# An audio block's attention: softmax sums and differences taken for two groups at once, products with v over the four quarters of the array, and the causal mask written by ACT

## The chip, the cores and the metric

The kernel runs on one core of one Trainium2 chip. The metric is the device time of one execution in microseconds (us), the median of several runs. The engines are called by the profile's names: PE (matrix products and transposes into PSUM), DVE (vector), ACT (activations), POOL (general), and SP, which only issues DMAs here. Each works through its own list in order. They meet at semaphores.

## The reference

The input is 64 sequences of 750 samples. Each gives 10 patches of 128 samples, so there are 640 tokens of width 512, with 8 heads. What matters here is the attention and what it feeds:

```python
h = patches @ W.T + b                                   # 640 x 512
x = layernorm(h);  q, k = x @ wq.T, x @ wk.T            # 1024 wide each
v = x @ wv.T
# each head is split in two halves: 16 score matrices of 10 x 10 per sequence
attn = softmax(q k^T / sqrt(dh) + causal)
attn = attn[:, :8] - attn[:, 8:] * lmbda                # the difference of two softmaxes
o = attn @ v;  o = o * rsqrt(mean(o*o over 8) + eps) * (1 - L_INIT)
h = h + o @ wo.T
# then h = h + ternary(w_proj) . relu(ternary(w_fc) . layernorm(h))^2
# ternary(w): sign(w) * mean|w| where |w| > 0.7 mean|w|, else 0
```

## The kernel before

The program is one list of instructions for each engine, written by hand in Python functions (`audio_block`); order and waits are fixed when it is built. No scheduler moves anything.

**Groups.** Six sequences make a group of 60 tokens, so there are `NG` = 11 groups, the last with 40 tokens. Two groups make a tile T (T = 0 to 5). A round g of the attention works on group g:

- PE, `scores(g)`: one product of an identity with the mask (bf16, 512 columns) writes the mask, -1e30 where a key may not be seen, into the PSUM bank `s_acc[g % 2]`. Then 16 products of 64 x 64 quarters of the array add q times k. For g >= 2 it waits until DVE has read this bank's scores of round g - 2 (`d_rdy`).
- DVE, `minus_max(g)`: a maximum (`mx`), then scores minus maximum into the buffer `e[g % 3]` (`d_rdy`).
- ACT, `exps(g)`: the exponential in place (`e_rdy`).
- DVE, `sums(g)`: the sums over keys (`ssum`), a reciprocal (`sinv`) and the factor of the second softmax (`ratio`, `rat_rdy`). It is called one round later: `sums(g - 1)` stands in round g.
- POOL, `combine(g)`: e times ratio, then the difference into `a` (`a_rdy`).
- PE, `transpose_a(T)` and `apply(T)`: four transposes, then 16 products with v into the two banks of `o_ps` (one for each group of the tile), after ACT has copied the transposes to `ats` (`scale_keys(T)`). `output(T)` on ACT takes the result out.

**Other work in the rounds.** The q and k of groups 6 to 10 are still being computed. PE (`project`) fills a ring of three banks; ACT drains the q banks into `qt`, DVE the k banks into `kt`, and a bank is filled again only when its reader is done. `scores(6)` is the first that needs this second half, so ahead of it PE waits until every q and k of the half is drained. ACT also takes the signs and absolute sums of the feed-forward weights in the rounds: `sign_fc`/`abs_fc` (1280 elements) in rounds 0 to 2, then `sign_proj`/`abs_proj` (512 elements) from round 3 on.

**After the rounds** PE runs through transposes of o, the product with wo (`project_out`), transposes of z and the feed-forward products. ACT's functions there include `z_row`, `z_hi` and the `rel` of the first feed-forward block.

The loop that sets PE's order in the rounds:

```python
for g in range(NG):
    scores(g)
    project(fill[g], fill[g + 1])
    if g >= 4 and g % 2 == 0:
        transpose_a((g - 4) // 2)
    ...
    if g >= 5 and g % 2 == 1:
        apply((g - 5) // 2)
```

Of the kernel before, what the change touches and what calls it, by code (L numbers as in the profile page):

```python
# [39 lines left out]
P = 128  # L40
# [27 lines left out]
HALF_G = (6, NG - 6)  # L68
FFN_TILES = ((0, 3), (3, TT))
# [7 lines left out]
PROJ_DVE = {k + 7: k for k in range(HC)}  # L77
QK_ORDER = [c for j in range(NPAIR) for c in (j, NPAIR + j)]
# [8 lines left out]
def audio_block(nc, w_pos, xw, b, lam, wqkv, wo, w_fc, w_proj, out):  # L87
    with ExitStack() as ctx:
# [53 lines left out]
        ratio = at("ratio", [P, 3, NHP], F32, region(48))  # L142
# [47 lines left out]
        rw = region(18432)  # L190
# [54 lines left out]
        kv_ev = sem("kv_ev")  # L245
        s_mm, d_rdy, e_rdy, rat_rdy, a_rdy = sem("s_mm"), sem("d_rdy"), sem("e_rdy"), sem("rat_rdy"), sem("a_rdy")
# [94 lines left out]
        def _(pool):  # L341
# [43 lines left out]
            def combine(g):  # L385
                T, i = divmod(g, 2)
                n_key = live(g)
                eg, ag = e[g % 3][:, :, 0:n_key], a[T % 2]
                if T >= 2 and i == 0:
                    pool.wait_ge(at_mm, T - 1)  # L390
                pool.wait_ge(rat_rdy, g + 1)
                link(pool.tensor_tensor(eg[:, NHP:, :], eg[:, NHP:, :],  # L392
                                        ratio[:, g % 3, :].unsqueeze(2).to_broadcast([P, NHP, n_key]), ALU.mult))
                pool.tensor_tensor(ag[:, :, i, 0:n_key], eg[:, NHP:, :], eg[:, 0:NHP, :], ALU.add).then_inc(a_rdy, 1)
# [60 lines left out]
        def _(act):  # L455
# [25 lines left out]
            def sign_proj(c):  # L481
                act.wait_ge(ld_proj[c // 5], 16)
                act.activation(qproj[:, c, :], proj_raw[:, c, :], ACT.Sign).then_inc(sgnp_rdy, 1)

            def abs_proj(c):
                act.wait_ge(sgnp_rdy, c + 1)
                act.activation(proj_raw[:, c, :], proj_raw[:, c, :], ACT.Abs,
                               accum_out=part[:, 1, c:c + 1]).then_inc(abs_rdy, 1)
# [94 lines left out]
            for g in range(NG):  # L583
# [21 lines left out]
            sign_proj(6)  # L605
# [17 lines left out]
            z_root(0)
            abs_proj(9)
# [31 lines left out]
        def _(dve):  # L656
# [92 lines left out]
            def minus_max(g):  # L749
# [479 lines left out]
```

## Time and profile before

| what | value |
|---|---|
| median of 3 runs | 152.15 us (151.87 to 152.55) |
| the profiled execution's own time | 152.61 us |
| its span (first to last instruction) | 150.8 us |
| busy: PE, DVE, ACT, POOL | 141.2, 106.8, 82.4, 60.3 us |
| granted TensorE clock | 1.000 over the span |
| the chain that ended last | PE 67%, DVE 21%, ACT 7% of the span |

The rounds of the attention lie between 44 and 79 us. A busy share is an average over stages with different limits, so a stage has to be read by its own rows. Busy PE time counts the pipelined end of each product, and products overlap. An instruction's duration on ACT or DVE is also longer than the distance to the next one on that engine, by about 0.1 us.

### The profile page before, as it was taken

To read this page: it belongs to the slowest core of one execution; us is meant where nothing else is said; L and a number is where in the kernel's file an instruction comes from. 1 tells how busy PE (TensorE), PEld (TensorE's weight loads), DVE (VectorE), ACT (ScalarE), POOL (GpSimd) and SP (SyncE) were. 2 spreads that over 40 slices of the span, in tenths; PEclk is the share of its full clock that TensorE was granted. 3 is DMA by queue.
4 is the path that set the end of the run, shared out by engine and by line. 5 is a ranking of instruction groups with operands and counts; after the bars stand their busy time and mean duration, and the time that the engine had idled before them with its cause. 6 is when DMAs were issued, how large, how long until landed. Compare 5 with 4: busy or idle time off the path is not lost.

```text
span 150.8 us, 3362 instructions
## 1 busy us (share of the span) xinstructions
PE 141.2 (94%) x1311; PEld 110.6 (73%) x1317; DVE 106.8 (71%) x228; ACT 82.4 (55%) x177; POOL 60.3 (40%) x85
## 2 busy tenths in 40 slices
PE   7999998999999998899887999998999899999992
PEld 6659998998868877777876877885475766644481
DVE  0189825736678999799999999957988999420131
ACT  3202333348895978968797775744598744410000
POOL 7800000059500345333332707993567994330000
DMA  5799999539400000000000000000000000011112
GB/s 181 225 418 417 410 372 423 219 69 431 205 0 4 0 7 0 4 0 4 0 7 0 0 0 2 4 0 0 0 4 0 0 2 0 4 70 70 70 70 70
DMA packets 3903, 14.18 MB, mean 94 GB/s; under 512 B 560, under 2 KB 816, under 8 KB 3504
## 3 DMA queue, kind: packets, MB, share of 16 engines
q1 hardware_dynamic: 3888, 13.98, 24.2%
q8 instruction: 10, 0.16, 0.4%
q14 instruction: 5, 0.04, 0.1%
HBM read 12.67 MB, written 1.31 MB: 93 GB/s over the span
## 4 chain that ended last, share of the span: by engine, by line
PE 67%; DVE 21%; ACT 7%; issue 2%; POOL 1%; DVEq 0%; POOLq 0%
PE bank L944 45%; PE o_ps L944 17%; DVE e L756 4%; DVE mx L753 4%; DVE ssum L761 3%; ACT qt L513 2%; PE bank L1072 2%; PE bank L1088 1%; DVE kt L734 1%; DVE squ L903 1%; DVE ms L769 1%; DVE v L737 1%; DVE sinv L762 1%; PE o_ps L964 1%; DVE ztl L802 1%
## 5 line engine op out<-in xcount | busy, mean ns | idle before, releaser
L447 POOL TENSOR_TENSOR gl<-squ,gh 128x384 f16<-128x384 f32 (+1 forms) x20 | 18.8, 956 | 11.7 <-ACT gh L581 11.7
L944 PE MATMUL bank<-zth,qfc 128*128 128x256 f16 (+2 forms) x84 | 22.2, 293 | 1.1 <-DVE ztl L802 1.0
L944 PE MATMUL bank<-ztl,qfc 128*128 128x256 f16 (+2 forms) x84 | 22.3, 293 | 0.0
L944 PE MATMUL o_ps<-qproj,gh 128*128 128x512 f16 (+1 forms) x60 | 19.6, 344 | 0.0
L944 PE MATMUL o_ps<-qproj,gl 128*128 128x512 f16 (+1 forms) x60 | 19.5, 344 | 0.0
L944 PE MATMUL bank<-wc,wqkv_s 128*128 128x129 f32 x160 | 19.3, 274 | 0.0
L944 PEld LDWEIGHTS bank<-wc,wqkv_s 128*128 128x128 f32 x160 | 18.7, 191 | 0.6 <-issue 0.5
L392 POOL TENSOR_TENSOR e<-e,ratio 128x240 f32<-128x240 f32 (+1 forms) x11 | 6.3, 576 | 29.6 <-DVE ratio L763 29.6
L640 ACT ACTIVATE rel<-bank 128x384 f32<-128x384 f32 (+1 forms) x20 | 8.7, 435 | 10.5 <-PE bank L944 10.5
L492 ACT ACTIVATE mt<-bank 128x258 f32<-128x258 f32 x10 | 3.9, 388 | 18.3 <-PE bank L944 18.3
L944 PE MATMUL bank<-kt,qt 64*60 64x60 f32 (+1 forms) x352 | 11.7, 217 | 1.5 <-issue 0.8
L911 DVE SCALAR_TENSOR_TENSOR orow<-o_ps,sout,h 128x512 f32<-128x512 f32 (+1 forms) x6 | 4.0, 660 | 12.9 <-PE o_ps L944 12.9
L944 PEld LDWEIGHTS bank<-zth,qfc 128*128 128x128 f16 x84 | 8.2, 98 | 5.8 <-DVE ztl L802 1.7
L944 PE MATMUL bank<-ph,mh 128*128 128x360 f32 (+1 forms) x32 | 11.5, 360 | 0.9 <-ACT qt L513 0.4
L903 DVE SCALAR_TENSOR_TENSOR squ<-bank,rel 128x384 f32<-128x384 f32 (+1 forms) x20 | 9.7, 484 | 3.6 <-ACT rel L640 3.3
L944 PEld LDWEIGHTS bank<-kt,qt 64*60 64x60 f32 (+1 forms) x352 | 10.3, 130 | 2.7 <-issue 2.7
L407 POOL CAST wo_h<-wo_s 128x512 fp32r<-128x512 f32 x4 | 2.4, 613 | 24.1 <-PE bank L944 24.1
L533 ACT ACTIVATE e<-e,rq 128x480 f32<-128x480 f32 (+1 forms) x11 | 7.5, 683 | 5.6 <-DVE e L756 5.5
L944 PEld LDWEIGHTS bank<-ztl,qfc 128*128 128x128 f16 x84 | 8.2, 98 | 3.1
L944 PE MATMUL bank<-pl,mh 128*128 128x360 f32 (+1 forms) x32 | 10.1, 316 | 0.0
L944 PE MATMUL bank<-ph,ml 128*128 128x360 f32 (+1 forms) x32 | 10.1, 314 | 0.0
L944 PEld LDWEIGHTS o_ps<-qproj,gh 128*128 128x128 f16 x60 | 5.9, 98 | 4.6 <-DVE qproj L747 0.5
(150 smaller groups left out, 342.3 us busy)
## 6 DMA issues: line engine op xcount, KB each, us to landing
wqkv_s<-wqkv SPq DMA_DIRECT2D x10, 512.0 KB, 10.5
fc_raw<-w_fc SPq DMA_DIRECT2D x4, 640.0 KB, 8.4
proj_raw<-w_proj SPq DMA_DIRECT2D x2, 1280.0 KB, 7.6
wo_s<-wo SPq DMA_DIRECT2D x1, 1024.0 KB, 16.5
out<-orow SPq DMA_DIRECT2D x4, 256.0 KB, 2.0
pt_wcol<-xw SPq DMA_DIRECT2D x1, 576.0 KB, 3.7
wpos<-w_pos SPq DMA_DIRECT2D x1, 258.0 KB, 2.7
b_b<-b SPq DMA_DIRECT2D x1, 256.0 KB, 6.5
```

The costliest lines, as they stand in the source:

```text
L392: link(pool.tensor_tensor(eg[:, NHP:, :], eg[:, NHP:, :], ratio[:, g % 3, :].unsqueeze(2).to_broadcast([P, NHP, n_key]), ALU.mult))
L447: pool.tensor_tensor(gl[:, c, t0 * P:t1 * P], squ[k % 3][:, 0:(t1 - t0) * P], gh[:, c, t0 * P:t1 * P], ALU.subtract).then_inc(gl_rdy, 1)
L492: act.activation(mt[:, 2 * f:2 * f + 2, :], fold_acc[f % 2][:, 0:2 * FWS].rearrange("p (c w) -> p c w", w=FWS)[:, :, 0:FW], ACT.Copy).then ...
L513: act.activation(qt[:, c, t0:t1], ring[u % 3][:, 0:t1 - t0], ACT.Identity, bias=bias_column(half, c)).then_inc(q_ev, 1)
L533: act.activation(eg, eg, ACT.Exp, scale=rq8[:, g:g + 1]).then_inc(e_rdy, 1)
L640: act.activation(rel[k % 3][:, 0:n_tok], fc_acc[k % 3][:, 0:n_tok], ACT.Relu, scale=H_SCALE / Z_SCALE).then_inc(rel_rdy, 1)
L753: link(dve.tensor_reduce(mx[:, g % 2, :], s3, AX.X, ALU.max))
L756: dve.tensor_tensor(e[g % 3][:, :, 0:n_key], s3, mx[:, g % 2, :].unsqueeze(2).to_broadcast([P, NPAIR, n_key]), ALU.subtract).then_inc(d_rd ...
L761: link(dve.tensor_reduce(ssum[:, g, :], e[g % 3][:, :, 0:live(g)], AX.X, ALU.add))
L903: dve.scalar_tensor_tensor(squ[k % 3][:, 0:n_tok], fc_acc[k % 3][:, 0:n_tok], H_SCALE / Z_SCALE, rel[k % 3][:, 0:n_tok], ALU.mult, ALU.mul ...
L911: dve.scalar_tensor_tensor(orow[m % 2][:, 0:d1 - d0], pj_acc[m % 2][:, 0:d1 - d0], sout[:, :], h[:, i, d0:d1], ALU.mult, ALU.add).then_inc ...
L944: return pe.matmul(o, l, r, start=start, stop=stop, skip_group_check=True)
```

## The change

1. `SUM_PARTS` cuts the groups into (0,1), (2,3), (4,5), (6,7), 8, 9, 10. `sums` and `combine` work on a part: one reduction, reciprocal and ratio for two groups, and two POOL instructions of double size. `sums` of a pair stands in rounds 2, 4, 6 and 8; before, one group's sums stood in each of rounds 1 to 9. `e` becomes one tensor with four buffers, and `minus_max(g)` waits for the combine of group g - 4's part.
2. From round 2 on, PE no longer multiplies the mask. ACT copies it into the score bank ahead of its exponential of round g - 2, and PE waits for that (`seed_rdy`).
3. `sign_proj`/`abs_proj` take two chunks (1024 elements) at a time: two signs and two sums in rounds 3 to 6, and three pairs of them after the rounds; before, six pairs of 512 stood in the rounds and four after.
4. `apply` goes over the four quarters of the array in turn.

```diff
+SUM_PARTS = ((0, 2), (2, 4), (4, 6), (6, 8), (8, 9), (9, 10), (10, NG))
+PROJ_ACT = {3: 0, 4: 0, 5: 1, 6: 1}
-        e = [at(f"e{i}", [P, NPAIR, GTOK], F32, rw + 2048 * i) for i in range(3)]
+        e = at("e", [P, 4, NPAIR, GTOK], F32, rw)
+        def sum_part(g):
+            return [g0 <= g < g1 for g0, g1 in SUM_PARTS].index(True)
...
-            def combine(g):
+            def combine(b):
+                g0, g1 = SUM_PARTS[b]
+                (T, i), m, n_key = divmod(g0, 2), g1 - g0, live(g1 - 1)
...
-                pool.wait_ge(rat_rdy, g + 1)
+                pool.wait_ge(rat_rdy, b + 1)
...
             def exps(g):
                 act.wait_ge(d_rdy, g + 1)
-                eg = e[g % 3][:, :, 0:live(g)]
+                if g + 2 < NG:
+                    n = live(g + 2)
+                    act.activation(s_acc[g % 2].rearrange("p (c k) -> p c k", k=GP)[:, :, 0:n], mask[:, :, 0:n],
+                                   ACT.Copy).then_inc(seed_rdy, 1)
+                eg = e[:, g % 4, :, 0:live(g)]
                 act.activation(eg, eg, ACT.Exp, scale=rq8[:, g:g + 1]).then_inc(e_rdy, 1)
...
-                if 3 <= g < 9:
-                    sign_proj(g - 3)
-                    abs_proj(g - 3)
+                if g in PROJ_ACT:
+                    sign_proj(PROJ_ACT[g]) if g % 2 else abs_proj(PROJ_ACT[g])
...
             z_row(2)
+            sign_proj(4)
             z_hi(2)
+            abs_proj(4)
...
-                if g >= 3:
-                    dve.wait_ge(a_rdy, g - 2)
+                if g >= 4:
+                    dve.wait_ge(a_rdy, sum_part(g - 4) + 1)
...
-            def sums(g):
-                dve.wait_ge(e_rdy, g + 1)
+            def sums(b):
+                g0, g1 = SUM_PARTS[b]
+                m = g1 - g0
+                dve.wait_ge(e_rdy, g1)
...
-                if 1 <= g < NG - 1:
-                    sums(g - 1)
+                if g in (2, 4, 6, 8):
+                    sums(g // 2 - 1)
+                if g == NG - 2:
+                    sums(sum_part(NG - 3))
...
                 if g >= 2:
-                    pe.wait_ge(d_rdy, g - 1)
-                mm(s_acc[g % 2], ident_b[:, :], mask[:, :, :].rearrange("p c k -> p (c k)"), True, False)
+                    pe.wait_ge(seed_rdy, g - 1)
+                else:
+                    mm(s_acc[g % 2], ident_b[:, :], mask[:, :, :].rearrange("p c k -> p (c k)"), True, False)
...
-                for i in gps(T):
-                    r0, n = GP * i, live(2 * T + i)
-                    for j in range(NHP):
-                        for s in range(2):
+                quads = [(i, s) for i, s in ((0, 0), (1, 1), (0, 1), (1, 0)) if i in gps(T)]
+                for j in range(NHP):
+                    for i, s in quads:
+                        r0, n = GP * i, live(2 * T + i)
...
```

How the lists stand now. First ACT, rounds 4 and 5. Before (`e` is the exponential, `ats` the scaled transpose, `qt` a drained q bank, `qproj` a sign, `proj_raw,part` an absolute sum):

```order
L533 ACTIVATE e_135<-e_135,rq_71 128x480
L539 ACTIVATE ats_139<-bank,rk 128x512
L513 ACTIVATE qt<-bank,bias 128x280 x2
L483 ACTIVATE qproj<-proj_raw 128x512
L487 ACTIVATE proj_raw,part<-proj_raw 128x512
L533 ACTIVATE e_136<-e_136,rq_71 128x480
L513 ACTIVATE qt<-bank,bias 128x280
```

The same two rounds of ACT in the changed kernel:

```order
L543 ACTIVATE bank<-mask 128x8x60
L546 ACTIVATE e<-e,rq_71 128x480
L552 ACTIVATE ats_137<-bank,rk 128x512
L522 ACTIVATE qt<-bank,bias 128x280 x2
L496 ACTIVATE proj_raw,part<-proj_raw 128x1024
L543 ACTIVATE bank<-mask 128x8x60
L546 ACTIVATE e<-e,rq_71 128x480
L522 ACTIVATE qt<-bank,bias 128x280
```

Each exponential has a write of the mask ahead of it, and the sign of 512 and sum of 512 have become a sum of 1024 (its sign stands in round 3).

Second, DVE from round 5 to the maximum of round 7. Before:

```order
L756 TENSOR_TENSOR e_136<-bank,mx 128x480
L734 SCALAR_TENSOR_TENSOR kt<-bank,bias,r_b 128x280 x2
L761 TENSOR_REDUCE ssum<-e_135 128x8
L762 RECIPROCAL sinv<-ssum 128x4
L763 SCALAR_TENSOR_TENSOR ratio<-ssum,neglam,sinv 128x4
L753 TENSOR_REDUCE mx<-bank 128x8
L756 TENSOR_TENSOR e_134<-bank,mx 128x480
L737 TENSOR_TENSOR v<-bank,cv_b 128x512
L761 TENSOR_REDUCE ssum<-e_136 128x8
L762 RECIPROCAL sinv<-ssum 128x4
L763 SCALAR_TENSOR_TENSOR ratio<-ssum,neglam,sinv 128x4
```

The same stretch of DVE in the changed kernel:

```order
L766 TENSOR_TENSOR e<-bank,mx 128x480
L744 SCALAR_TENSOR_TENSOR kt<-bank,bias,r_b 128x280 x2
L763 TENSOR_REDUCE mx<-bank 128x8
L766 TENSOR_TENSOR e<-bank,mx 128x480
L747 TENSOR_TENSOR v<-bank,cv_b 128x512
L773 TENSOR_REDUCE ssum<-e 128x16
L776 RECIPROCAL sinv<-ssum 128x8
L777 SCALAR_TENSOR_TENSOR ratio<-ssum,neglam,sinv 128x8
```

The sums of group 4 have moved behind the maximum of round 6, where they are taken with those of group 5 in one reduction of 960 elements.

Third, PE at the start of round 6, where the second half of q and k is first used. Before:

```order
L944 MATMUL o_ps<-v,ats_139 64x64 x16
L944 MATMUL bank<-mask,ident_b 128x512
L944 MATMUL bank<-kt,qt 60x60 x16
L944 MATMUL bank<-mh,ph 128x512
L944 MATMUL bank<-ml,ph 128x512
L944 MATMUL bank<-mh,pl 128x512
```

The same place of PE in the changed kernel:

```order
L960 MATMUL o_ps<-v,ats_137 64x64 x16
L960 MATMUL bank<-kt,qt 60x60 x16
L960 MATMUL bank<-mh,ph 128x512
L960 MATMUL bank<-ml,ph 128x512
L960 MATMUL bank<-mh,pl 128x512
```

The product with the mask is gone; the scores of group 6 now stand directly behind the products with v.

## Rows read from the trace of the kernel before

**Rows 1.** by stage: us, busy us of each engine, TensorE clock, DMA share, GB/s

```profile
46.77:61.88 15.11, 14.11 (x240) 12.31 (x236) 14.14 (x34) 13.76 (x27) 5.15 (x8) 1.00 0.01 3
63.39:78.95 15.56, 14.36 (x273) 12.19 (x276) 15.00 (x33) 12.91 (x26) 5.77 (x9) 1.00 0.02 4
80.44:101.24 20.80, 20.80 (x152) 16.99 (x153) 19.04 (x40) 13.94 (x33) 12.70 (x10) 1.00 0.00 1
```

**Rows 2.** the chain that ended last, ahead of round 6: start, us, what

```profile
61.88 0.37 issue
62.25 1.12 PE bank L944 x32
```

**Rows 3.** ACT in order of time, rounds 0-5: start, us, what, [idle before]

```profile
46.77 0.70 ACT L533 ACTIVATE e<-e,rq 128x480 f32<-128x480 f32 x1 [1.77 <-DVE e L756]
47.37 0.48 ACT L513 ACTIVATE qt<-bank,bias 128x280 f32<-128x280 f32 x1
47.75 1.26 ACT L479 ACTIVATE fc_raw<-fc_raw 128x1280 f32<-128x1280 f32 x1
...
50.35 1.27 ACT L475 ACTIVATE qfc<-fc_raw 128x1280 f16<-128x1280 f32 x1
...
54.82 0.70 ACT L533 ACTIVATE e<-e,rq 128x480 f32<-128x480 f32 x1 [0.79 <-DVE e L756]
...
57.59 0.70 ACT L533 ACTIVATE e<-e,rq 128x480 f32<-128x480 f32 x1 [0.42 <-DVE e L756]
58.19 0.67 ACT L539 ACTIVATE ats<-bank,rk 128x512 f32<-128x512 f32 x1
...
59.52 0.64 ACT L483 ACTIVATE qproj<-proj_raw 128x512 f16<-128x512 f32 x1
60.18 0.63 ACT L487 ACTIVATE proj_raw<-proj_raw 128x512 f32<-128x512 f32 x1
...
60.81 0.68 ACT L533 ACTIVATE e<-e,rq 128x480 f32<-128x480 f32 x1
61.40 0.47 ACT L513 ACTIVATE qt<-bank,bias 128x280 f32<-128x280 f32 x1
```

**Rows 4.** DVE in order of time, rounds 9 and 10

```profile
73.25 0.65 DVE L753 TENSOR_REDUCE mx<-bank 128x8 f32<-128x480 f32 x1
73.93 0.66 DVE L756 TENSOR_TENSOR e<-bank,mx 128x480 f32<-128x480 f32 x1
74.51 0.64 DVE L761 TENSOR_REDUCE ssum<-e 128x8 f32<-128x480 f32 x1
75.18 0.18 DVE L762 RECIPROCAL sinv<-ssum 128x4 f32<-128x4 f32 x1
75.39 0.22 DVE L763 SCALAR_TENSOR_TENSOR ratio<-ssum,neglam,sinv 128x4 f32<-128x4 f32 x1
75.54 0.48 DVE L753 TENSOR_REDUCE mx<-bank 128x8 f32<-128x320 f32 x1
```

**Rows 5.** the chain that ended last, behind the rounds

```profile
78.72 0.23 DVE ratio L763
...
79.02 0.60 POOL e L392
...
79.69 0.70 POOL a L394
...
80.44 0.66 PE bank L1048 x4
```

**Rows 6.** PE in order of time, products with v of tile 4

```profile
82.45 0.97 PE L944 MATMUL o_ps<-v,ats 60*64 60x64 f32 x32
```

**Rows 7.** ACT in order of time, behind the rounds

```profile
82.56 0.57 ACT L553 ACTIVATE ot<-bank 128x480 fp32r<-128x480 f32 x1 [0.28 <-PE bank L1072]
...
101.72 0.60 ACT L574 ACTIVATE zth<-bank 128x512 f16<-128x512 f32 x1 [1.88 <-PE bank L1088]
103.75 0.49 ACT L640 ACTIVATE rel<-bank 128x384 f32<-128x384 f32 x1 [1.44 <-PE bank L944]
```

More of the change, by code:

```diff
@@ L141, in audio_block @@
         epss = at("epss", [P, 2 * NT, NHP], F32, region(192))
-        ratio = at("ratio", [P, 3, NHP], F32, region(48))
+        ratio = at("ratio", [P, 4, NHP], F32, region(64))
         ms = at("ms", [P, 2 * NT, NHP, RMSW], F32, region(1536))
@@ L195, in audio_block @@
         b_b = at("b_b", [P, D], F32, rw + 8768)
-        diag = at("diag", [P, TT, P], F32, rw + 10816)
-        rsel = at("rsel", [P, NG, GTOK], F32, rw + 10816 + 2560)
-        e = [at(f"e{i}", [P, NPAIR, GTOK], F32, rw + 2048 * i) for i in range(3)]
-        a = [at(f"a{i}", [P, NHP, 2, GP], F32, rw + 6144 + 2048 * i) for i in range(2)]
-        ats = [at(f"ats{i}", [P, NHP, 2, GP], F32, rw + 10240 + 2048 * i) for i in range(2)]
-        osq = [at(f"osq{i}", [P, 2, NHP, DH], F32, rw + 14336 + 2048 * i) for i in range(2)]
+        diag = at("diag", [P, TT, P], F32, rw + 11776)
+        rsel = at("rsel", [P, NG, GTOK], F32, rw + 11776 + 2560)
+        e = at("e", [P, 4, NPAIR, GTOK], F32, rw)
+        a = [at(f"a{i}", [P, NHP, 2, GP], F32, rw + 7680 + 2048 * i) for i in range(2)]
+        ats = [at(f"ats{i}", [P, NHP, 2, GP], F32, rw + 11776 + 2048 * i) for i in range(2)]
+        osq = [at(f"osq{i}", [P, 2, NHP, DH], F32, rw + 15872 + 2048 * i) for i in range(2)]
         assert top[0] <= nc.sbuf_usable_end, (top[0], nc.sbuf_usable_end)
@@ L384, in _ @@
             pool.wait_ge(consts, 7)
[L385 to L388 removed]
+            def combine(b):
+                g0, g1 = SUM_PARTS[b]
+                (T, i), m, n_key = divmod(g0, 2), g1 - g0, live(g1 - 1)
+                eg = e[:, g0 % 4:g0 % 4 + m, :, 0:n_key]
+                ag = a[T % 2][:, :, i:i + m, 0:n_key].rearrange("p j g k -> p g j k")
                 if T >= 2 and i == 0:
                     pool.wait_ge(at_mm, T - 1)
[L391 to L394 removed]
+                pool.wait_ge(rat_rdy, b + 1)
+                link(pool.tensor_tensor(eg[:, :, NHP:, :], eg[:, :, NHP:, :],
+                                        ratio[:, g0 % 4:g0 % 4 + m, :].unsqueeze(3).to_broadcast([P, m, NHP, n_key]),
+                                        ALU.mult))
+                pool.tensor_tensor(ag, eg[:, :, NHP:, :], eg[:, :, 0:NHP, :], ALU.add).then_inc(a_rdy, 1)
             def normalize(T):
@@ L426, in _ @@
             last.then_inc(pads_rdy, 1)
-            for g in range(NG - 1):
-                combine(g)
-            combine(NG - 1)
+            for b in range(len(SUM_PARTS)):
+                combine(b)
             for T in range(2, NT):
@@ L479, in abs_fc, with sign_proj, abs_proj @@
                 act.activation(fc_raw[:, k, :], fc_raw[:, k, :], ACT.Abs, accum_out=part[:, 0, k:k + 1]).then_inc(abs_rdy, 1)
[L481 to L488, printed above, removed]
+            def sign_proj(p):
+                if p in (0, 2):
+                    act.wait_ge(ld_proj[p // 2], 16)
+                act.activation(qproj[:, 2 * p:2 * p + 2, :], proj_raw[:, 2 * p:2 * p + 2, :],
+                               ACT.Sign).then_inc(sgnp_rdy, 1)
+            def abs_proj(p):
+                act.wait_ge(sgnp_rdy, p + 1)
+                act.activation(proj_raw[:, 2 * p:2 * p + 2, :], proj_raw[:, 2 * p:2 * p + 2, :], ACT.Abs,
+                               accum_out=part[:, 1, p:p + 1]).then_inc(abs_rdy, 1)
             for f in range(NPC):
@@ L861, in _ @@
             mean_squares(0)
-            sums(NG - 2)
+            sums(sum_part(NG - 2))
             rms_factors(0)
@@ L866, in _ @@
             rms_factors(1)
-            sums(NG - 1)
+            sums(sum_part(NG - 1))
             sum_squares(3)
@@ L921, in _ @@
                     z_factors(2)
-                    dve.wait_ge(abs_rdy, KD + HC)
-                    dve.tensor_reduce(psm[:, 1:2], part[:, 1, :], AX.X, ALU.add).then_inc(ab_rdy, 1)
+                    dve.wait_ge(abs_rdy, KD + HC // 2)
+                    dve.tensor_reduce(psm[:, 1:2], part[:, 1, 0:HC // 2], AX.X, ALU.add).then_inc(ab_rdy, 1)
                 if k == 6:
```

35 lines of the change are left out of this document (17 added, 18 removed).

## The prediction, made before the changed kernel was run

> **What bounds the kernel now.** I read the busy time by stage first. In the columns of [rows 1] (PE, weight loads, DVE, ACT, POOL) the rounds up to 61.88 us are tight on three engines at once: PE 14.11, DVE 14.14 and ACT 13.76 of 15.11 us. From 63.39 to 78.95 us DVE is nearly full (15.00 of 15.56). From 80.44 us PE is the bound (20.80 of 20.80). So a saving in the rounds counts only where it moves the next hand-over: the start of the maximum at 63.39 us, the ratio of group 9 at 78.72, and through POOL the start of PE's run at 80.44 [rows 5].
>
> Then the chain ahead of round 6. It goes through ACT: the last q bank of the second half is drained from 61.40 for 0.47 us, to 61.87 [rows 3]. PE needs 0.37 us to get past the product with the mask (that wait is called "issue"), and starts the scores of group 6 at 62.25 [rows 2]. DVE takes their maximum at 63.39, where the second row of [rows 1] begins. So ACT's list from 46.77 to 61.87 sets round 6, and PE's mask product costs something only at its end.
>
> Last, the distances in ACT's list [rows 3], each from one start to the next. An exponential takes 0.60 (46.77 to 47.37) and a drained q bank 0.38. The sum over 1280 elements takes 1.26 and the sign of 1280 takes 1.17 (1.27 less the 0.10 by which neighbours overlap). The scaled transpose takes 0.57, the sign of 512 0.66 and the sum of 512 0.63. The list holds six exponentials (3.60), seven q banks at 0.38 and the last at 0.47 (3.13), two sums and a sign of the first weight (3.69), one transpose (0.57) and two signs and two sums of 512 (2.58), in all 13.57 us. The stretch is 15.11 long, so ACT waits 1.54 us in it, of which the rows show 0.79 and 0.42 for DVE's e. That is all the room there is.
>
> **The change, part by part.**
>
> *Mask written by ACT.* Six writes come ahead of the last q bank (one in each of rounds 0 to 5). No row shows an ACT copy of 480 elements from SBUF to PSUM. The nearest below is the copy of 480 from PSUM to SBUF, 0.57 long [rows 7], so 0.47 in the list. The nearest above is the exponential, 0.60 in the list. The sign of 512 is 0.64 long from SBUF, which at 480 gives 0.60 or a little more. I take 0.50: six are 3.0 us (2.8 to 3.6). Less than nothing is excluded, since nothing is removed from ACT for it.
>
> The Trainium skill (ScalarE: Activation LUTs, "What ACT_TABLE_LOAD costs") gives 186 ns plus 0.833 ns an element for an activation with immediate scale and bias, and an overlap of about 93 ns. That would be 586 ns long and 0.49 in the list, and the sum would come out 0.04 us lower by it. The same page ("Step-by-step: what each stage is for") says that ScalarE writes PSUM faster than SBUF, which speaks for less again. No row of before shows either.
>
> *Signs later.* In rounds 3 to 5 the 2.58 us of signs and sums of 512 give way to one sign and one sum of 1024. From 512 (0.63) to 1280 (1.26) the length grows 0.63 in 768 elements, so 1024 is 1.05 long. The sign takes 0.95 in the list, the sum 1.05, together 2.0: 0.58 saved.
>
> *ACT's list walked through.* Start 46.77, as before. Round 0: 0.50 + 0.60 + 0.38 + 1.26 = 2.74, to 49.51. Round 1: 0.50 + 0.60 + two banks 0.76 + sign 1.17 = 3.03, to 52.54. Round 2: 2.74, to 55.28. In round 3 it needs DVE's e of group 3. Before, that was there at 54.8 (ACT starts on it at 54.82). Now a pair's sums stand ahead of it instead of one group's, 0.51 more (below), and the k banks ahead of them are late too, because ACT's q banks of round 1 are a microsecond late and the three banks are one ring. So it comes between 55.3 and 56.3; I take 55.8, a wait of 0.5. Round 3: 0.50 + 0.60 + 0.38 + 0.95, to 58.2. Round 4: 0.50 + 0.60 + 0.57 + 0.76 + 1.05, to 61.7. Round 5: mask and exponential 1.10, then the bank 0.47, to 63.3. That is **1.4 us later** than 61.87: 3.0 - 0.58 = 2.42 of work, of which 1.0 falls into waits that were there.
>
> *No mask product on PE.* The 0.37 us between the drained bank and the scores shrink to a hand-over of about 0.05: -0.32. In other rounds the scores wait for ACT's write instead of DVE's e, some 0.5 later, while 0.3 of product goes. They have most of a round of room there. Round 6 then starts its maximum at 63.39 + 1.4 - 0.3 = 64.5, **+1.1**.
>
> *Sums of two groups.* One group's sums take 1.03 in DVE's list (74.51 to 75.54 [rows 4]). The reduction of a pair has 960 elements. The maximum goes from 0.65 to 0.48 for 160 elements fewer, so 480 more cost 0.51, and a pair takes 1.54 against 2.06 (1.03 and 2.06 are the ends of what it can be). Four pairs save 2.1 us. But where? Up to the maximum of round 6 five sums go and two pairs come, -2.1, and there DVE waits for PE and ACT. Between that maximum and the ratio of group 9, five single sums (groups 5 to 9, 5.15) are replaced by the pairs (4,5) and (6,7) and two singles: 3.08 + 2.06 = 5.14. So **nothing** of it is left in the stretch where DVE is the bound.
>
> *POOL on pairs.* One combine takes 1.37 (79.02 to 80.39 [rows 5]), a pair at most twice that, 2.74. DVE overwrites the buffers of groups 0 and 1 in round 4, behind two maxima at 0.68 and an e at 0.58 [rows 4] and a k bank: 1.94 and more. It could be late by up to 0.4. But ACT comes to round 4 only at 58.2, later than that e, so it is hidden. If that cover were gone it would cost 0.4. The last parts (8, 9, 10) are single, so the step from 78.72 to 80.44 keeps its length.
>
> *Quarters.* The 32 records of products with v take 0.97 [rows 6]. With all four quarters working they could take half. Only tile 4's lie in PE's full run, and what follows them needs ACT's `ot`, done at 83.13 [rows 7] against 83.4 for the products' end. So 0 to 0.25 is gained; I take 0.1. The Trainium skill (TensorEngine Tiling (Array Packing), "Key Properties") says that different tiles load weights and multiply in parallel, but under "Gotcha 1: PSUM Pressure" that different row tiles can't use one PSUM bank at a time. Here the halves of rows write different banks, so by it the full half would be saved. It would change the end by no more than the 0.25 above.
>
> *Signs and sums after the rounds.* The new sign of 1024 stands ahead of `z_hi(2)`, before which ACT idled 1.88 us, and the sum ahead of the first `rel`, before which it idled 1.44 [rows 7]. Both fit at 0.95 and 1.05. Without that cover they would cost up to 2 us.
>
> **The sum.** +1.1 (round 6) + 0.0 (DVE's stretch) - 0.1 (quarters) = **+1.0 us**. The profiled execution took 152.61 with a span of 150.8, so it would become 153.6 with a span of 151.8. The median of the runs is 0.46 below the profiled time; I add the same 1.0 to it: **153.15**, some 0.7% slower. Its own range: the write's price gives -0.2 to +0.6, the wait in round 3 -0.5 to +0.5, the quarters -0.15 to +0.1. Together 152.5 to 154.2.
>
> **The rivals.**
>
> 1. *The writes fit into the waits: no change, 151.8.* If ACT's write to PSUM takes 0.30 in its list, the added work is 1.8 - 0.58 = 1.2, less than the 1.54 of waits. Then the last q bank is drained when it was, and what is left is the mask product (-0.3) and the quarters (-0.1). For it: PSUM is another destination than in the rows. Against: every copy of such a size costs 0.47 or more. 0.22.
> 2. *Faster: the sums' 2.1 us reach round 6, about 150.2.* DVE's list ahead of round 6 is 2.1 shorter. If ACT came through by then too (its waits of 1.54 vanish, since DVE's e comes earlier), everything would move by up to 1.9. The point from which this decides: 13.57 + 6s - 0.58 below 14.7, so a write s of 0.29 or less with all waits gone. Against it: the waits depend on PE as well. 0.10.
> 3. *TensorE's clock falls: about 155.5.* It is granted 1.00 in all stages [rows 1], with PE busy 14.11 of 15.11 us. Now 1.9 us of mask products are gone in rounds 2 to 7 and ACT's lateness is added, so PE idles about 4 of 16 us there. At the lower of its two levels a round's PE work (14.36 busy in some five rounds) would outlast DVE's; one such round costs about 2.4. The Trainium skill (TensorE: Matmul & The Clock Gate, "HAM oscillation — how this bites in real kernels") says that waits between bursts of products can bring the clock down; by it this would happen if the new gaps are long enough. No trace of before shows a fall. 0.06.
>
> The forecast's case has the rest, 0.62.
>
> **How the numbers follow.** Half a per cent, 0.76 us, is about what a measurement of this kernel can tell from no change. The forecast's own range lies above +0.76 for about nine tenths of its weight, with rival 3 that makes slower 0.63. Rival 1 and the low end of the forecast make the same 0.25. Rival 2 and a little of rival 1 make faster 0.12. The range of 8 in 10 leaves out rival 2 and most of rival 3: 151.5 to 154.7.
>
> **What would show it.** In the trace after: the write of the mask 0.55 to 0.62 long. ACT without a gap from 46.8 to 63.3 but for about 0.5 ahead of round 3. The last q bank ending near 63.3 and the scores of group 6 directly behind it. The maximum of round 6 at 64.5. From there to the ratio of group 9 the same 15.3 us as before. The reduction of a pair 1.15 long. PE's run starting near 81.5. I am wrong if the write is under 0.3 in the list, if DVE waits for `e`'s buffers in rounds 4 to 8, or if the clock is not 1.00.

## The result, and the profile after

| kernel | median | runs | ratio to before, 95% interval |
|---|---|---|---|
| before | 151.95 us (151.47 to 152.55) | 12 | 1 |
| changed | 153.2 us (152.82 to 154.15) | 12 | 1.0089 [1.007, 1.0109] |

The changed kernel is 1.25 us slower. Its profiled execution took 152.84 us with a span of 151.0, at a granted clock of 1.00.

The two profiled executions differ by 0.87 us before the change does anything: the maximum of round 0 starts at 45.39 us before and at 44.52 after. In the fourteen profiles of this document it lies between 44.43 and 45.63, in no order that follows the parts of the change. So below, places in the rounds are counted from that maximum (m0), and stages are compared by their length. The three of them add up to 1.09 us for these two executions:

| stage (us) | before | after | difference | forecast |
|---|---|---|---|---|
| m0 to the maximum of round 6 | 18.00 | 19.47 | +1.47 | +1.1 |
| from there to the ratio of group 9 | 15.33 | 15.07 | -0.26 | 0.0 |
| from there to the end of the span | 72.09 | 71.97 | -0.12 | -0.1 |

DVE of the changed kernel in order of time: start, us, what, [idle before]. The first row is m0.

```profile
44.52 0.66 DVE L763 TENSOR_REDUCE mx<-bank 128x8 f32<-128x480 f32 x1 [0.57 <-PE bank L960]
...
56.32 0.66 DVE L766 TENSOR_TENSOR e<-bank,mx 128x480 f32<-128x480 f32 x1 [0.16 <-POOL a L402]
57.49 0.51 DVE L744 SCALAR_TENSOR_TENSOR kt<-bank,bias,r_b 128x280 f32<-128x280 f32 x1 [0.52 <-PE bank L960]
57.92 1.14 DVE L773 TENSOR_REDUCE ssum<-e 128x16 f32<-128x960 f32 x1
...
59.48 0.15 DVE L751 TENSOR_SCALAR am<-o_ps 128x1 f32<-128x1 f32 x1
...
63.99 0.66 DVE L763 TENSOR_REDUCE mx<-bank 128x8 f32<-128x480 f32 x1 [1.96 <-PE bank L960]
...
77.69 0.17 DVE L790 SCALAR_TENSOR_TENSOR epss<-ssum 128x24 f32<-128x24 f32 x1
...
79.06 0.22 DVE L777 SCALAR_TENSOR_TENSOR ratio<-ssum,neglam,sinv 128x4 f32<-128x4 f32 x1
```

The maximum of round 6 (63.99) now has 1.96 us of idle DVE ahead of it, so the sums that the pairs save up to there buy nothing. The same stages as in [rows 1], from ACT's first instruction of round 0 on (us, then busy us of PE, weight loads, DVE, ACT, POOL, then the clock):

```profile
45.90:62.80 16.90, 13.66 (x238) 11.76 (x232) 13.23 (x27) 16.07 (x30) 4.41 (x4) 1.00 0.01 2
63.99:79.29 15.30, 13.07 (x271) 10.79 (x272) 14.81 (x30) 11.22 (x20) 5.68 (x6) 1.00 0.01 3
80.78:101.58 20.80, 20.67 (x153) 16.80 (x154) 19.15 (x40) 14.78 (x28) 12.64 (x10) 1.00 0.00 1
```

In the first row ACT has gone from 13.76 busy of 15.11 to 16.07 of 16.90. It is the fullest engine there now, and the stage is 1.79 longer.

ACT in that stage, for comparison with [rows 3]:

```profile
45.90 0.57 ACT L543 ACTIVATE bank<-mask 128x480 f32<-128x480 bf16 x1 [1.78 <-DVE e L766]
46.41 0.68 ACT L546 ACTIVATE e<-e,rq 128x480 f32<-128x480 f32 x1
...
53.07 1.27 ACT L486 ACTIVATE fc_raw<-fc_raw 128x1280 f32<-128x1280 f32 x1
...
55.15 0.58 ACT L543 ACTIVATE bank<-mask 128x480 f32<-128x480 bf16 x1 [0.71 <-DVE e L766]
...
56.62 1.05 ACT L491 ACTIVATE qproj<-proj_raw 128x1024 f16<-128x1024 f32 x1
...
59.97 1.07 ACT L496 ACTIVATE proj_raw<-proj_raw 128x1024 f32<-128x1024 f32 x1
...
61.23 0.58 ACT L543 ACTIVATE bank<-mask 128x480 f32<-128x480 bf16 x1
61.74 0.68 ACT L546 ACTIVATE e<-e,rq 128x480 f32<-128x480 f32 x1
62.33 0.47 ACT L522 ACTIVATE qt<-bank,bias 128x280 f32<-128x280 f32 x1
```

The writes of the mask are 0.56 to 0.58 long. Six of them stand in the stretch, and they take 0.49 to 0.51 in the list (45.90 to 46.41, 61.23 to 61.74). The stretch to the end of the last q bank has grown from 15.10 to 16.90.

The chain that ended last, where [rows 2] showed it before:

```profile
58.00 1.07 DVE ssum L773
...
60.54 0.67 DVE e L766
61.23 0.58 ACT bank L543
61.81 0.61 ACT e L546
62.42 0.39 ACT qt L522
62.81 0.04 issue
62.86 1.11 PE bank L960 x32
```

The 0.37 of "issue" between the q bank and the scores has become 0.04, and a write of 0.58 stands in the chain. The chain comes to ACT only at 61.23, from DVE's e of group 5 with a pair's sums further ahead. In the kernel before it came to ACT at 57.59 and stayed there until the last q bank:

```profile
56.90 0.67 DVE e L756
57.59 0.70 ACT e L533
```

Behind the rounds the chain reads (compare [rows 5, 6]):

```profile
80.03 0.70 POOL a L402
...
80.78 0.66 PE bank L1065 x4
...
82.93 0.62 PE o_ps L960 x32
83.55 0.13 issue
83.68 2.09 PE bank L960 x8
```

### The profile page after: what moved, and what is told of

It is laid out like the page before. It is cut to its first block, busy times and chain, and to the rows that moved or that the text cites. A ratio compares the mean times of both kernels' runs of the same rounds, so it can differ in the third digit from the quotient of the medians.

```text
span 151.0 us, 3322 instructions
## 1 busy us (share of the span) xinstructions
PE 138.8 (92%) x1307; PEld 108.2 (72%) x1308; DVE 104.6 (69%) x216; ACT 84.2 (56%) x171; POOL 58.7 (39%) x77
## 4 chain that ended last, share of the span: by engine, by line
PE 66%; DVE 20%; ACT 8%; issue 2%; POOL 1%; DVEq 0%; POOLq 0%
PE bank L960 44%; PE o_ps L960 16%; DVE ssum L773 4%; DVE e L766 3%; DVE mx L763 3%; ACT qt L522 2%; PE bank L1089 2%; ACT e L546 2%; PE bank L1105 1%; DVE squ L919 1%; DVE ms L783 1%; DVE v L747 1%; ACT bank L543 1%; DVE kt L744 1%; PE o_ps L980 1%
## 5 line engine op out<-in xcount | busy, mean ns | idle before, releaser
L399 POOL TENSOR_TENSOR e<-e,ratio 128x480 f32<-128x480 f32 (+2 forms) x7 | 5.6, 798 | 32.7 <-DVE ratio L777 32.7
L763 DVE TENSOR_REDUCE mx<-bank 128x8 f32<-128x480 f32 (+1 forms) x11 | 7.0, 638 | 4.0 <-PE bank L960 3.9
```

What stands on the lines that cost most here:

```text
L399: link(pool.tensor_tensor(eg[:, :, NHP:, :], eg[:, :, NHP:, :], ratio[:, g0 % 4:g0 % 4 + m, :].unsqueeze(3).to_broadcast([P, m, NHP, n_key ...
L763: link(dve.tensor_reduce(mx[:, g % 2, :], s3, AX.X, ALU.max))
```

## The experiments

Twelve kernels, each timed against the kernel before. They ran in three sets, with medians of the kernel before of 151.89 us (act_mask_only, mask_on_pe, no_pairs, pair_before_round_6), 151.82 (before_sums5_early, best_pairs, best_without_quarters, only_quarters) and 151.81 (the other four). The three columns of lengths are the stages of the table above, read from the rows of `mx`, `ratio` and the last instruction of each profile.

| run | ratio, 95% interval | m0 to max. 6 | to ratio 9 | to the end |
|---|---|---|---|---|
| before | 1 | 18.00 | 15.33 | 72.09 |
| changed | 1.0089 [1.007, 1.0109] | 19.47 | 15.07 | 71.97 |
| act_mask_only | 1.0094 [1.007, 1.0118] | 19.33 | 15.32 | 72.04 |
| mask_on_pe | 0.9986 [0.9968, 1.0005] | 18.16 | 15.06 | 72.00 |
| no_pairs | 1.0055 [1.0036, 1.0074] | 19.10 | 15.31 | 71.93 |
| only_pairs | 1.0002 [0.9982, 1.0022] | 18.13 | 15.06 | 72.10 |
| only_signs | 0.9995 [0.9976, 1.0015] | 17.88 | 15.31 | 72.06 |
| only_quarters | 0.9986 [0.9967, 1.0005] | 17.99 | 15.33 | 71.96 |
| pair_before_round_6 | 1.0018 [0.9996, 1.0039] | 19.51 | 14.01 | 71.98 |
| before_sums5_early | 0.9963 [0.9942, 0.9984] | 18.57 | 14.26 | 72.04 |
| best_without_quarters | 0.9969 [0.9949, 0.9989] | 17.82 | 14.88 | 72.11 |
| best_pairs | 0.9944 [0.9921, 0.9967] | 17.82 | 14.61 | 72.00 |
| masks_split | 0.9904 [0.9882, 0.9926] | 17.85 | 14.14 | 72.01 |
| masks_split_at_7 | 0.9905 [0.9878, 0.9931] | 17.83 | 14.00 | 72.00 |

### Which part costs it

**act_mask_only**: before, with the write by ACT alone.

```diff
 def exps(g):
     act.wait_ge(d_rdy, g + 1)
+    if g + 2 < NG:
+        act.activation(s_acc[g % 2]..., mask[:, :, 0:n], ACT.Copy).then_inc(seed_rdy, 1)
...
-    mm(s_acc[g % 2], ident_b[:, :], mask..., True, False)      # for g >= 2
+    pe.wait_ge(seed_rdy, g - 1)
```

> The kernel before with one part of the change alone: ACT writes the mask, PE does not. Sums by single groups, signs of 512, products with v as before. Theory A: six writes of 0.49 in ACT's list are 2.9 us, with no signs taken away, so the last q bank is 1.2 to 2.0 us later, less 0.3 for the product that is gone: +1.0 to +1.7 us. Theory B: under +0.5 us, since ACT's waits of 1.5 us take most of it up and the pairs are missing.

Measured: 153.54 us (153.16 to 153.9), 1.0094: theory A. The whole loss is there with this part alone: the maximum of round 6 comes 1.33 later.

**mask_on_pe**: the changed kernel with the mask multiplied by PE again (the same lines, the other way round).

> The changed kernel with one part undone: PE multiplies the mask again in every round (waiting for DVE's e), ACT writes none. Theory A (ACT's six writes of the mask, 0.49 us each in its list, push the last q bank of the second half back): the maximum of round 6 returns to within 0.2 us of where it stood before, and the time to 0.0 to 0.4 us under the kernel before, 1.3 to 1.6 us under the changed kernel. Theory B (the pairs do it: DVE's e of group 3 comes late behind a pair's sums, and POOL's double combine holds a buffer): the time stays 0.8 us or more over the kernel before, since pairs and buffers are left in.

Measured: 151.62 us (151.43 to 152.31), 0.9986: theory A. The loss is gone. Its chain ahead of round 6 has the 0.37 of issue again:

```profile
61.37 0.39 ACT qt L522
61.76 0.37 issue
62.13 1.12 PE bank L956 x32
```

**no_pairs**: the changed kernel with each group's sums by themselves.

```diff
-SUM_PARTS = ((0, 2), (2, 4), (4, 6), (6, 8), (8, 9), (9, 10), (10, NG))
+SUM_PARTS = tuple((g, g + 1) for g in range(NG))
...
-                if g in (2, 4, 6, 8):
-                    sums(g // 2 - 1)
+                if 1 <= g < NG - 1:
+                    sums(g - 1)
```

> The changed kernel with sums and combines by single groups again (four buffers kept). Theory A: nothing of the pairs' 2.1 us reached the end, so it stays within 0.4 us of the changed kernel, +0.8 to +1.3 us against the kernel before. Theory B (pairs are what costs): it comes back to within 0.4 us of the kernel before. Theory C (the pairs do bring their 2.1 us and hide a larger loss by the mask): it is 1 us or more slower than the changed kernel.

Measured: 152.84 us (152.5 to 153.57), 1.0055. Theory A. The pairs save nothing. They cost 0.37 at round 6 (19.47 against 19.10) and give 0.24 back behind it. ACT's wait in round 3 is shorter without them; its write starts 8.72 behind ACT's first instruction (46.79) where it is 9.25 in the changed kernel:

```profile
55.51 0.57 ACT L543 ACTIVATE bank<-mask 128x480 f32<-128x480 bf16 x1 [0.18 <-DVE e L766]
```

**only_pairs**: before with `SUM_PARTS`, the new `sums` and `combine` and four buffers for e.

> The kernel before with one edit: sums and combine on two groups at once, with four buffers for e. Mask, signs and quarters as before. Theory A (pairs shorten DVE's list by 2.1 us only where it waits anyway, and bring 0.26 us behind round 6 because the small epss falls beside less of POOL's difference): the maximum of round 6 comes 0.0 to 0.2 later than 18.00 behind that of round 0, the ratio of group 9 15.06 behind it instead of 15.33, together 0.1 to 0.25 us less, ratio 0.9985 to 0.9995. Theory B (fewer and longer instructions save overhead that reaches the end): 0.8 us less or more, ratio 0.995 or below.

Measured: 151.9 us (151.57 to 152.51), 1.0002. Theory A by the stages (+0.13 and -0.27); the runs can't tell the 0.1 left from nothing. 2.1 us less of DVE's list are worth next to nothing: they come out of the part in which DVE waits for ACT's last q bank anyway.

**only_signs**: before with the merged and later signs and sums.

```diff
-                if 3 <= g < 9:
-                    sign_proj(g - 3)
-                    abs_proj(g - 3)
+                if g in PROJ_ACT:
+                    sign_proj(PROJ_ACT[g]) if g % 2 else abs_proj(PROJ_ACT[g])
```

> The kernel before with one edit: the signs and sums of the second feed-forward weight are taken two chunks at a time, two of each in rounds 3 to 6 and the others behind the rounds. Theory A (ACT's list sets round 6 and is 0.58 us shorter in rounds 3 to 5, but some of that becomes a wait for DVE's e): the last q bank ends 0.0 to 0.25 us earlier than 16.49 behind the maximum of round 0, the rest is the same, the whole 0.0 to 0.25 us less, ratio 0.9985 to 1.000. Theory B (those 0.58 us reach round 6 in full): 0.5 us less, ratio 0.9965. Theory C (the merged signs behind the rounds delay z's rows): slower by 0.3 us or more.

Measured: 151.89 us (151.29 to 152.51), 0.9995: theory A. The maximum of round 6 comes 0.12 earlier for 0.58 less work.

**only_quarters**: before with the new order of `apply`.

```diff
-                for i in gps(T):
-                    r0, n = GP * i, live(2 * T + i)
-                    for j in range(NHP):
-                        for s in range(2):
+                for j in range(NHP):
+                    for i, s in quads:
+                        r0, n = GP * i, live(2 * T + i)
```

> The kernel before with one edit: the products with v go over the four quarters of the array in turn. Theory A (hidden but for 0.1 us behind the rounds): 0.1 us less than before, ratio 0.9993, within what can be told from no change; the stretch from the ratio of group 9 to the end 0.1 us shorter than the 72.09 of before, the rounds as before. Theory B (PE is close to the bound in the rounds, 14.11 of 15.11 us busy, so each faster tile counts): 0.35 us a tile in three of the tiles, 1 us less, ratio 0.993.

Measured: 151.83 us (151.5 to 152.35), 0.9986: theory A, 0.13 less in the last stage.

### Where the sums stand

**pair_before_round_6**: the changed kernel with the sums of groups 4 and 5 at the end of round 5, in DVE's wait of 1.96.

```diff
-                if g in (2, 4, 6, 8):
-                    sums(g // 2 - 1)
+                if g in (2, 4, 5, 8):
+                    sums({2: 0, 4: 1, 5: 2, 8: 3}[g])
```

> The changed kernel with one call moved: the sums of groups 4 and 5 stand on DVE at the end of round 5, ahead of the maximum of round 6, where DVE idles 1.96 us in the changed kernel, instead of behind it. Theory A (from the maximum of round 6 on DVE is the bound, ahead of it it waits): the stretch from that maximum to the ratio of group 9 shrinks by a pair's 1.5 us, less what the pair sticks out of the idle time (the exponential of group 5 ends only at 62.4, so the pair ends near 64.0, about where the maximum starts), in all 1.0 to 1.5 us faster than the changed kernel, that is -0.2 to +0.3 us against the kernel before. Theory B (the end is set by ACT or PE, not by DVE's list): within 0.4 us of the changed kernel.

Measured: 152.05 us (151.8 to 152.9), 1.0018. Theory A. The stretch from round 6 to the ratio of group 9 went from 15.07 to 14.01 and round 6 came only 0.04 later. The pair's sums that left the stretch were worth 1.56, and 1.06 of it was gained: behind the shorter list DVE now waits 0.42 for PE ahead of the maximum of round 8. So DVE's list is what bounds that stretch, as the prediction had it, but PE is only about 1 us behind it there.

**before_sums5_early**: the same move in the kernel before, with single sums.

```diff
-                if 1 <= g < NG - 1:
+                if 1 <= g < NG - 1 and g != HALF_G[0]:
                     sums(g - 1)
+                if g == HALF_G[0] - 1:
+                    sums(g)
```

> The kernel before with one edit: the sums of group 5 stand at the end of round 5, ahead of the maximum of round 6, instead of behind it. No pairs, no mask by ACT. Theory A (what counts is the number of sums between the maximum of round 6 and the ratio of group 9, pairs or not): DVE waited 0.89 us ahead of round 6's maximum (62.50 to 63.39) and the sums take 1.03, so the maximum comes 0.15 later and the stretch behind it is 1.03 shorter: 0.9 us less than before, ratio 0.994. Theory B (the pairs are needed for that gain, since a single group's sums ahead of the maximum wait for the exponential of group 5, or leave POOL late): 0.3 us less than before or none, ratio 0.998 or above.

Measured: 151.57 us (151.0 to 151.88), 0.9963. That is 0.56 us less by the ratio and by the stages (0.25 by the medians), where A had 0.9 and B 0.3: neither. The stretch became 1.07 shorter, as A said, with no wait in it. But round 6 came 0.57 later instead of 0.15. DVE's rows show why:

```profile
62.76 0.72 DVE L763 SCALAR_TENSOR_TENSOR ratio<-ssum,neglam,sinv 128x4 f32<-128x4 f32 x1
63.41 0.64 DVE L753 TENSOR_REDUCE mx<-bank 128x8 f32<-128x480 f32 x1
```

This ratio took 0.72 and not 0.22. See the last section.

### Putting the parts where they pay

**best_pairs**: the changed kernel with the mask on PE, the product ahead of the wait for the second half, and the sums as in pair_before_round_6.

```diff
 def scores(g):
+    if g >= 2:
+        pe.wait_ge(d_rdy, g - 1)
+    mm(s_acc[g % 2], ident_b[:, :], mask..., True, False)
     if g in (0, HALF_G[0]):
         ...                                   # wait for every q and k of the half
-    if g >= 2:
-        pe.wait_ge(seed_rdy, g - 1)
```

> The changed kernel with three edits: the mask is multiplied by PE again and not written by ACT; that product is issued ahead of the wait for the second half's banks, in each round from 2 on; the sums of groups 4 and 5 stand at the end of round 5 instead of behind the maximum of round 6. Pairs, quarters and late signs stay. Theory A (the three terms are independent: ACT's writes cost 1.3 us ahead of round 6, the product behind the last q bank 0.3, and 1.06 us of sums can leave the stretch in which DVE is the bound): in the run with the mask on PE, DVE waited 1.80 us (61.47 to 63.27) ahead of round 6's maximum. The pair's sums take 1.57 there, so that they end near 63.0, where the scores of group 6 end once the product is out of the way (63.27 - 0.32 = 62.95). The maximum of round 6 comes near 17.9 us behind that of round 0 (18.0 before), the ratio of group 9 is 14.0 behind it (15.33 before), the rest 0.1 shorter: 1.5 us less than before, ratio 0.990. Theory B (round 6 hangs on PE's and DVE's hand-overs, and the gap is not free once ACT's lateness is gone): the exponential of group 5 ends 61.37, the sums come late and push the maximum of round 6 by 0.5 or more, and the saving is 0.9 us or less, ratio 0.994 or above.

Measured: 150.92 us (150.68 to 151.74), 0.9944, 0.9 us less. Neither theory holds whole. Round 6 came 0.18 earlier, as A said. The stretch behind it was 14.61 and not 14.0. What took 0.6 back is mainly a longer wait of DVE, in round 8 (0.42 in pair_before_round_6):

```profile
67.07 0.68 DVE L743 TENSOR_TENSOR v<-bank,cv_b 128x512 f32<-128x512 f32 x1
68.67 0.66 DVE L759 TENSOR_REDUCE mx<-bank 128x8 f32<-128x480 f32 x1 [0.93 <-PE bank L956]
```

PE had no gap to speak of from the scores of group 6 to those of group 8:

```profile
62.10 1.09 PE L956 MATMUL bank<-kt,qt 64*60 64x60 f32 x32 [0.61 <-ACT qt L522]
...
64.35 0.38 PE L956 MATMUL bank<-mask,ident_b 128*128 128x512 bf16 x1
...
66.58 0.69 PE L956 MATMUL o_ps<-v,ats 60*64 60x64 f32 x32
67.53 1.09 PE L956 MATMUL bank<-kt,qt 64*60 64x60 f32 x32 [0.25 <-issue]
```

Once DVE's list was shorter there, PE with its mask products was the longer one. (The product with the mask of group 8 has no record in this trace; it lies in the 0.25.)

**best_without_quarters**: best_pairs with `apply` as before.

> The kernel of the run best_pairs with the products with v in the order of before (group by group, not over the four quarters). Theory A (the quarters are worth 0.1 us, only where tile 4's products lie in PE's full run, as in the prediction): 0.1 us more than best_pairs, not to be told apart from it; the products of tile 4 take 0.97 us in the chain instead of 0.62 but only a third of the difference reaches the end. Theory B (the record of 0.62 against 0.97 counts in full, and once more where PE is close to the bound in the rounds): 0.35 us or more above best_pairs, ratio at least 0.0023 above that run's.

Measured: 151.32 us (151.03 to 152.05), 0.9969, 0.0025 above best_pairs, where theory B had 0.0023 or more. The intervals of the two runs overlap, but the stages show 0.38: theory B. The quarters bring 0.27 in the stretch in which PE has become the bound, and 0.11 at the end. In the kernel before they bring only the latter.

**masks_split**: best_pairs with the masks of groups 8 to 10 written by ACT, in rounds 6 to 8.

```diff
 def exps(g):
+    if 6 <= g < NG - 2:
+        act.activation(s_acc[g % 2]..., mask[:, :, 0:n], ACT.Copy).then_inc(seed_rdy, 1)
...
+    if g >= 8:
+        pe.wait_ge(seed_rdy, g - 7)
+    else:
         mm(s_acc[g % 2], ident_b[:, :], mask..., True, False)
```

> The kernel of the run best_pairs with one edit: the masks of groups 8 to 10 are written by ACT (in rounds 6 to 8, where ACT waits 0.68, 0.23, 1.21 and 2.74 us ahead of its exponentials), those of groups 0 to 7 stay products of PE. Theory A (in best_pairs PE became the bound between the scores of group 6 and those of group 8: it worked without a gap from 62.10 to 67.53 and DVE waited 0.93 us for the maximum of round 8, where it had waited 0.42 in the run pair_before_round_6 with its masks by ACT): the product with the mask behind the products with v, 0.3 us and a hand-over, is gone, the wait of DVE shrinks from 0.93 to 0.5, and the whole is 0.45 us less than best_pairs, 150.45 us, ratio 0.9915. Theory B (DVE's wait in round 8 is for something else than PE's length, for example the transposes' copy by ACT, which comes 0.5 later behind a mask write): no gain over best_pairs, ratio 0.994.

Measured: 150.52 us (150.14 to 150.75), 0.9904: theory A. DVE's wait in round 8 is half as long:

```profile
67.64 0.66 DVE L763 TENSOR_REDUCE mx<-bank 128x8 f32<-128x480 f32 x1 [0.45 <-PE bank L960]
```

**masks_split_at_7**: and the mask of group 7 written by ACT in round 5, behind the last q bank.

```diff
                 evacuate(fill[g], fill[g + 1])
+                if g == 5:
+                    seed(5)
```

> As masks_split, and the mask of group 7 is written by ACT too, in round 5, but behind the last q bank and not ahead of it. Theory A (where a write stands in ACT's list decides its price, not that it is there): the last q bank ends 16.6 us behind the maximum of round 0 as in best_pairs, and not 18.3 as in the changed kernel; PE has one product less between the scores of groups 6 and 8, ACT's scaled transpose comes 0.5 later, which uses most of that up: 0.0 to 0.15 us less than masks_split. Theory B (a write in round 5 costs its 0.5 us wherever it stands, since ACT's list is full there): 0.3 us or more above masks_split.

Measured: 150.26 us (150.21 to 151.25), 0.9905: theory A. Not to be told from masks_split in the runs, 0.14 less in the stretch. The write stands behind the bank now:

```profile
61.16 0.70 ACT L549 ACTIVATE e<-e,rq 128x480 f32<-128x480 f32 x1 [0.40 <-DVE e L771]
61.76 0.48 ACT L522 ACTIVATE qt<-bank,bias 128x280 f32<-128x280 f32 x1
62.14 0.56 ACT L541 ACTIVATE bank<-mask 128x480 f32<-128x480 bf16 x1
```

The last q bank ends 16.61 behind m0 (m0 is 45.63), against 18.28 in the changed kernel. These two kernels are about 1.4 us faster than the kernel before and, by their ratios, 2.8 us faster than the changed one, out of the same parts.

## Why the prediction came out as it did

The main mechanism was right: ACT's writes ahead of round 6 cost what the kernel loses (act_mask_only, mask_on_pe), and nothing else in the change gives it back. 1.25 us were measured where 1.0 was forecast. But the step from [rows 3] to round 6 was 0.37 too small, and DVE's stretch, put at nothing, gave 0.26 back for a reason that the prediction did not have. That these two nearly cancel is luck.

- **The write's price** held: 0.50 was taken, 0.49 to 0.51 stand in the list, six of them 3.0 us. The formula that the prediction took from the Trainium skill (ScalarE: Activation LUTs, "What ACT_TABLE_LOAD costs"), 0.586 long and 0.49 in the list, agrees with the 0.57 within 0.02. The advantage of PSUM as a destination ("Step-by-step: what each stage is for") is small in these rows: the sign of 512 from SBUF to SBUF is 0.64 long [rows 3], which at 480 elements and 0.8 ns each is 0.61, so 0.04 more.
- **The walk through ACT's list failed in the size of the waits.** The term was 1.4 for the last q bank, of which 1.0 of 2.42 us of work falls into waits. It measured 1.80: only 0.6 fell into them. Up to the wait in round 3 the walk holds (forecast 8.51 from ACT's first instruction, 8.43 measured, 45.90 to 54.33). But DVE's e of group 3 let it go on at 9.25 and not at 9.03, a wait of 0.8 counted from 54.33 (0.71 in the row) and not 0.5. And there is a second one that the walk did not have: ahead of the write at 61.23 ACT is done with its sum at 61.02 (59.97 and 1.05) and waits 0.2 for DVE's e of group 5 (by the distances in the list; the row itself shows no idle). That e is late because a k bank came late (0.52 of idle DVE; PE was waiting for ACT's q bank to fill it) and a pair's sums of 1.56 (57.92 to 59.48) stand ahead of it. So ACT's lateness came back to ACT around the ring of three banks. The walk took ACT's list as what sets round 6 all the way from 46.77; in the chain it was that only from 57.59 on before, and from 61.23 on in the changed kernel.
- **The pairs and the ring of banks.** Against the kernel before (8.05 from ACT's first instruction, 46.77 to 54.82) the wait of round 3 ends 1.20 later in the changed kernel and 0.67 later in no_pairs. So the pair's sums are 0.53 of it, where 0.51 was taken, and the late k banks with all that stands behind them 0.67, where 0.47 was left for them. Round 6 comes 0.37 earlier without the pairs, which is as much as the miss, but not the same thing: the forecast already held a pair's part in round 3, and no_pairs has a wait of 0.26 in round 4 that the changed kernel lacks.
- **The mask product** on PE: -0.32 forecast, 0.37 to 0.04 measured.
- **The signs**: 0.58 less of ACT's work in rounds 3 to 5, with the lengths forecast (1.05 and 0.95 in the list). By only_signs it is worth 0.12 at round 6 where ACT has waits to swallow it; with ACT full it is worth about 0.23 (19.33 in act_mask_only to 19.10 in no_pairs, which also has the quarters).
- **DVE's stretch** was forecast at nothing and came out 0.26 shorter. The count of sums in it was right: before_sums5_early takes 1.07 out of it with one group's sums, pair_before_round_6 1.06 and a wait of 0.42 with a pair's. The difference is one small instruction, `epss`, 0.17 in place of 0.47 (last section).
- **POOL on pairs**: a pair takes 2.3 us, not up to 2.74. DVE waited 0.16 for a buffer of e in round 4, which the prediction had named as a sign of being wrong, but ACT did not come to that e until later (57.57), so it cost nothing there.
- **Quarters**: -0.1 forecast, and PE's run from 80.78 to 83.68 is 2.90 where it was 2.99 (80.44 to 83.43). The 32 products are in the chain for 0.62 and not 0.91, but 0.13 of wait stands behind them. The Trainium skill (TensorEngine Tiling (Array Packing), "Key Properties") has tiles in parallel, and the records agree as far as 0.69 in place of 0.97 [rows 6]; that is not half, though.
- **The late signs** fit as forecast: ACT still idles 0.92 ahead of `zth` and 0.40 ahead of `rel` behind them, where it idled 1.88 and 1.44 [rows 7]:

```profile
99.97 1.05 ACT L491 ACTIVATE qproj<-proj_raw 128x1024 f16<-128x1024 f32 x1
101.95 0.60 ACT L587 ACTIVATE zth<-bank 128x512 f16<-128x512 f32 x1 [0.92 <-PE bank L1105]
...
103.98 0.49 ACT L650 ACTIVATE rel<-bank 128x384 f32<-128x384 f32 x1 [0.40 <-PE bank L960]
```

- **The rivals.** Rival 1 needed a write of 0.30, rival 2 of 0.29; it is 0.50. (The 14.7 us from which rival 2 got its 0.29 is worked out nowhere. For 1.9 us less, 0.3 of it by the mask product, the list would have to be some 13.5 long, and the write under 0.1.) Rival 3 had PE idle about 4 of 16 us: it idles 3.24 of 16.90, and the clock stays 1.00 in all stages.

What stays open: which of the late k banks and late scores make the 0.67 in round 3; no run took them away one by one.

## What to carry to other kernels

Before work is moved to another engine, look in each round at which engine is full there: six writes ahead of the last q bank moved round 6 back by 1.33 us, three in rounds 6 to 8 cost nothing that the stages show, and they took 0.43 us off the stages because PE, which they relieve, had become the bound there. Fewer and larger instructions help only if they take time out of the stretch where that engine is the bound, and there the place of one counted for more: sums moved ahead of a wait shortened the stages by 1.0 us (from the changed kernel to pair_before_round_6), merging all of them by 0.1, which the runs can't tell from nothing. A saving uncovers the next engine: count how far the others are behind before adding gains up.

## What the runs showed of the hardware

**A DVE instruction can last longer while POOL's runs.** In the kernel before, `epss` (24 elements) took 0.47 us, in the changed one 0.17. DVE and POOL there, in the kernel before:

```profile
77.05 0.47 DVE L776 SCALAR_TENSOR_TENSOR epss<-ssum 128x24 f32<-128x24 f32 x1
```

```profile
76.78 0.69 POOL L394 TENSOR_TENSOR a<-e 128x240 f32<-128x240 f32 x1
```

`epss` starts 0.27 into POOL's difference and ends at 77.52, 0.05 behind that one's end. In the changed kernel POOL's `a` ends at 77.75, 0.06 after `epss` (77.69) starts, and `epss` takes 0.17. The six kernels with single sums have the long one (0.44 to 0.47), the eight with pairs the short one (0.17): the pairs change how far POOL has got by then. The ratio of 0.72 in before_sums5_early is the same thing at another place: it ends at 63.48, and POOL's difference beside it ends at 63.46:

```profile
62.76 0.70 POOL L394 TENSOR_TENSOR a<-e 128x240 f32<-128x240 f32 x1
```

These two instructions read both their operands from SBUF. Large ones that do so show it too. The next, in the kernel before, takes 1.77, and 1.27 where no POOL instruction was running as it began (at 107.42, the same form); it ends 1.07 behind POOL's:

```profile
86.15 1.77 DVE L747 SCALAR_TENSOR_TENSOR qfc<-fc_raw,thr,qfc 128x1024 f16<-128x1024 f32 x1
```

```profile
85.77 1.08 POOL L403 TENSOR_TENSOR on<-on,ny 128x512 f32<-128x512 f32 x1 [0.70 <-DVE ny L787]
```

The maxima, which read PSUM, and the sums of squares, with one operand, keep 0.65 and 0.62 to 0.68 beside POOL. But there are exceptions: in the changed kernel the `lx` of two elements, with one operand, takes 0.79 beside a POOL instruction that runs on for 1.7 more, and `lshift`, with two, takes 0.16 inside the same one (95.34).

```profile
93.89 0.79 DVE L830 TENSOR_SCALAR lx<-stat 128x2 f32<-128x2 f32 x1
```

```profile
93.54 2.86 POOL L442 TENSOR_SCALAR fc_raw<-fc_raw,thr 128x1024 f32<-128x1024 f32 x1
```

No run measured it by itself, so the cause is open; that it moves 0.3 us in DVE's full stretch and 0.5 ahead of round 6 is in the rows.

**ACT's write to PSUM**: 480 elements of bf16 from SBUF take 0.57, 320 take 0.44, so 0.8 ns an element and about 0.18 for the rest, as much as its copies out of PSUM.
